# Fetching a head's output weights by eight indirect DMAs of GpSimd in place of one DMA of SyncE

### What is the reference?

```python
q = jnp.einsum('bsd,hpd->bhsp', x, q_w.reshape(H, P, D))          # H = 8, P = 128, D = 256
k = jnp.einsum('bsd,hpd->bhsp', x, k_w.reshape(H, P, D))
xv = jnp.einsum('bsd,hedp->bshep', x, v_w.reshape(H, E, D, P))    # E = 8
v = jnp.einsum('bshep,bshe->bhsp', xv, gate_v)
att = jax.nn.softmax(jnp.einsum('bhqp,bhkp->bhqk', q, k) * SCALE, axis=-1)
ctx = jnp.einsum('bhqk,bhkp->bqhp', att, v)
weighted = ctx[:, :, :, None, :] * gate_o[..., None]
out = jnp.einsum('bshep,hepd->bsd', weighted, o_w.reshape(H, E, P, D))
```

### What was edited?

The table of output weights is seen as rows of 256 floats, one for each head, expert and input channel. A tile `o_rows` keeps on the chip the row numbers of the present head, one column for each expert, and a full step of 1024 is added to it once a head. GpSimd issues, at the top of a head, one indirect DMA for each expert, which fetches the 128 rows that a column names. A multiply of one column (`o_gate`) stands ahead of the eight. The fetch of the first head and that of every other head waits for the same split of the value weights as before.

```diff
-        o_src = L0_ffn_o_w.rearrange("e p d -> p e d")
+        o_table = L0_ffn_o_w.rearrange("e p d -> (e p) d")
+        o_rows = sb(sh, "o_rows", [P, E], I32)
+        o_gate = sb(sh, "o_gate", [P, 1])
+        o_step = sb(sh, "o_step", [P, E], I32)
+        rows_done = sem("rows_done")
...
-                    sp.wait_ge(v_split, h + 1)
-                    sp.dma_start(raw_o, o_src[:, bass.ds(h * E, E), :]).then_inc(wo_in, 16)
...
+                nc.gpsimd.iota(o_rows[:, :], pattern=[[P, E]], base=0, channel_multiplier=1).then_inc(rows_done, 1)
+                nc.gpsimd.iota(o_step[:, :], pattern=[[0, E]], base=E * P, channel_multiplier=0).then_inc(rows_done, 1)
+
+                def load_o(h):
+
+                    pool.wait_ge(v_split, h + 1)
+                    pool.wait_ge(rows_done, h + 2)
+                    nc.gpsimd.tensor_tensor(o_gate[:, :], ones[:, :], ones[:, :], ALU.mult)
+                    for e in range(E):
+                        nc.gpsimd.indirect_dma_start(
+                            out=raw_o[:, e, :], out_offset=None, in_=o_table,
+                            in_offset=bass.IndirectOffsetOnAxis(ap=o_rows[:, e:e + 1], axis=0)).then_inc(wo_in, 16)
+
                 def split_o_hi(h):
 
-                    pool.wait_ge(wo_in, h * 16 + 16)
+                    pool.wait_ge(wo_in, h * (16 * E) + 16 * E)
+                    nc.gpsimd.tensor_tensor(o_rows[:, :], o_rows[:, :], o_step[:, :], ALU.add).then_inc(rows_done, 1)
                     pool.wait_ge(out_ready, START + h * (B * OH))
...
                 def head(h, last):
 
+                    load_o(h)
                     merge_values(h, 0, range(TB - 1))
                     split_o_hi(h)
                     merge_values(h, 0, [TB - 1])
```

### Where does the old version spend its time?

One profiled execution on the slowest core, in us unless ns is written; L12 is line 12 of the kernel. 1 busy time (PEld: TensorE's weight loads), 2 busy tenths in 40 slices (PEclk: granted clock), 3 DMA queues, 4 the chain that ended last, 5 costly groups with the idle time before them and its releaser, 6 DMA issues. The chain is left out here.

```text
span 1572.7 us, 22781 instructions
## 1 busy us (share of the span) xinstructions
PE 1467.2 (93%) x7026; PEld 1221.0 (78%) x7026; DVE 1073.1 (68%) x2106; ACT 738.5 (47%) x1578; POOL 605.8 (39%) x736
## 2 busy tenths in 40 slices
PE   7299999999999999999999999999999999978899
PEld 6277878787878788787878787878787878866788
DVE  5857676767676767667676767676767676768962
ACT  4035454545454545454544545454545454644453
POOL 3414344353534353517243533444353534161500
PEclk9599999999999999999999999999999999997899
DMA  6111010100010010101010101010100000010000
GB/s 181 30 34 28 1 34 2 27 0 27 8 27 0 0 35 0 27 0 34 1 27 0 34 1 27 0 34 1 27 0 27 1 22 5 0 55 10 1 28 28
DMA packets 42758, 32.41 MB, mean 21 GB/s; under 512 B 3205, under 2 KB 41381, under 8 KB 42661
## 3 DMA queue, kind: packets, MB, share of 16 engines
q1 hardware_dynamic: 42660, 31.50, 6.9%
HBM read 27.27 MB, written 4.19 MB: 20 GB/s over the span
## 5 line engine op out<-in xcount | busy, mean ns | idle before, releaser
L661 POOL TENSOR_TENSOR acc<-acc,part_o 128x256 f32<-128x256 f32 x384 | 284.7, 741 | 209.2 <-DVE part_o L1019 189.1
L959 DVE SCALAR_TENSOR_TENSOR part_v<-pair,gate_v,part_v 128x128 f32<-128x128 f32 x640 | 181.3, 344 | 163.3 <-ACT part_v L857 163.3
L648 POOL TENSOR_TENSOR val<-part_v 128x128 f32<-128x128 f32 x128 | 58.7, 458 | 547.1 <-DVE part_v L959 547.1
L981 DVE TENSOR_TENSOR attnT_lo<-turn,attnT_hi 128x512 fp32r<-128x512 f32 x256 | 174.0, 689 | 90.6 <-ACT attnT_hi L875 89.8
L857 ACT ACTIVATE part_v<-pair,gate_v 128x128 f32<-128x128 f32 x384 | 116.2, 365 | 246.2 <-PE pair L729 244.4
L875 ACT ACTIVATE attnT_hi<-turn 128x512 fp32r<-128x512 f32 x256 | 151.2, 598 | 156.2 <-PE turn L767 152.8
L1019 DVE SCALAR_TENSOR_TENSOR part_o<-pair,gate_on,part_o 128x256 f32<-128x256 f32 x368 | 153.0, 478 | 53.0 <-ACT part_o L895 52.4
L783 PE MATMUL ctxp<-attnT_hi,val_hi 128*128 128x512 f32 x256 | 128.4, 502 | 41.2 <-DVE val_lo L970 41.2
L767 PEld LDWEIGHTS turn<-ident,attn 128*128 128x128 f32 x1024 | 134.0, 147 | 36.8 <-issue 4.8
L767 PE MATMUL turn<-ident,attn 128*128 128x128 f32 x1024 | 159.3, 283 | 0.0
L729 PE MATMUL pair<-wv_hi,yT_hi 128*128 128x512 f32 x512 | 159.2, 392 | 0.0
(11 more groups left out here) (217 smaller groups left out, 3076.4 us busy)
## 6 DMA issues: line engine op xcount, KB each, us to landing
raw<-in_L_ffn_v_w_dram SPq DMA_DIRECT2D x16, 512.0 KB, 5.1
raw<-in_L_ffn_o_w_dram SPq DMA_DIRECT2D x8, 1024.0 KB, 5.6
acc<-in_x_dram SPq DMA_DIRECT2D x4, 512.0 KB, 5.6
wqkT_scratch<-wqkT SPq DMA_DIRECT2D x4, 512.0 KB, 3.6
wqk<-wqkT_scratch SPq DMA_DIRECT2D x8, 256.0 KB, 2.7
out_dram<-acc SPq DMA_DIRECT2D x4, 512.0 KB, 2.9
qk_raw<-in_L_ffn_q_w_dram SPq DMA_DIRECT2D x1, 1024.0 KB, 9.4
qk_raw<-in_L_ffn_k_w_dram SPq DMA_DIRECT2D x1, 1024.0 KB, 11.9
```

What stands on the lines that cost most here:

```text
L648: nc.gpsimd.tensor_tensor(val[:, t, :], a0, a1, ALU.add).then_inc(val_chain, 1)
L661: ins = nc.gpsimd.tensor_tensor(row, row, part_o[:, n % RING, j, :], ALU.add)
L959: ins = nc.vector.scalar_tensor_tensor(out=part_v[:, n % RING, j, :], in0=value_banks(t)[:, e * P:(e + 1) * P], scalar=gate_v[:, n, e:e + ...
L981: nc.vector.tensor_tensor(attnT_lo[:, u % PT, :], bank_of(turn, n), f32(attnT_hi[:, u % PT, :]), ALU.subtract).then_inc(turn_done, 1)
```

### How long did it take before?

| | before |
|---|---|
| median of 3 runs | 1570.93 us (1569.89 to 1577.09) |
| span of the profiled execution | 1572.7 us (its only recorded time) |
| TensorE busy | 1467.2 us, 93% |
| VectorE busy | 1073.1 us, 68% |
| ScalarE busy | 738.5 us, 47% |
| GpSimd busy | 605.8 us, 39% |
| data moved | 32.41 MB, mean 21 GB/s |

### Faster or slower?

Change in run time: +0.4%.

| | before | after |
|---|---|---|
| median | 1569.48 us (18 runs, 1564.97 to 1577.09) | 1576.21 us (18 runs, 1571.02 to 1579.72) |
| ratio to before | 1 | 1.004, 95% interval 1.0028 to 1.0053 |
| span of the profiled execution | 1572.7 us | 1576.0 us (timed at 1577.78 us) |
| TensorE busy | 1467.2 us | 1465.7 us |
| GpSimd busy | 605.8 us | 669.6 us |

The change makes the kernel 0.4% slower, which is 6.3 us of 1569.48 us, with an interval of 4.4 to 8.3 us (the two medians as they stand are 6.73 us apart). It lies within the half per cent, though the interval's upper end is just over it, and within the range that was forecast.

A forecast was written before the change was run, and what follows sets the result against it. The prediction took TensorE to bound the attention part, busy 93% of the span. With GpSimd's issues hidden and weights landing before the split, the sum was 0 to 1 us: 1571.5 us, 8 times in 10 within 1567 to 1590.

The forecast's parts named there:

- the half per cent: Whole kernel: time within 0.5% of before, chance 0.70; slower by over 0.5% 0.27, faster by over 0.5% 0.03.
- the issues are hidden in the head's start: Head's start on GpSimd: eight indirect issues at 1 to 1.6 us, 8 to 13 us a head, a guess, delay nothing.
- ring of three partial tiles: ScalarE at a head's start: needs GpSimd's first merge only before its fourth tile's values, at about 600.07 us.
- the room: GpSimd at a head's start: 15.7 us (599.08 - 583.38) before anything waits, 1.96 us for each of eight issues.
- TensorE works without a gap at a head's start: Head's start: projection, value and score matmuls follow each other without a gap; TensorE busy 93% of the span.
- the weights land in time: Output weights in a head: land at about 603 us, by the present DMA's 5.6 us, before the split at 615.13.
- The sum is a change of 0 to 1 us: Whole kernel: SyncE's lost issue costs nothing, GpSimd's added work stays hidden, so the change is 0 to 1 us.
- The strongest way to slower: Each of eight heads: 2.4 us issues take 19.2 us, 3.5 us over, stalling TensorE: 28 us, 1599 us; no separate chance.

### Why the prediction came out near the time and still missed a term

**The main cause: at the end of the attention block GpSimd's drain takes 6.079 us in place of 0.824 us, 0.082 us more for each of the 64 DMAs that GpSimd has issued, and every engine waits for it at the block's barrier.** TensorE's gap there grows from 4.06 to 9.32 us, 5.26 us of the 6.3 us (4.4 to 8.3) that the kernel lost. With one drain of GpSimd added in the last head, where it idles for 15 us anyway, and everything else as in the change, the block's drain was 0.824 us again and the kernel took 1570.22 us, a ratio of 1.0007 (0.9995 to 1.0018) to before. The remaining 1 us lies within the intervals and isn't attributed. What GpSimd does with the DMAs in its drain no trace shows; that the drain's length goes by their number is shown.

**That the issues are hidden in the head's start: right, and for the reason given.** The forecast found 15.7 us that GpSimd may spend before ScalarE needs a slot of the ring of three partial tiles, and guessed 8 to 13 us for the eight issues. They took 10.2 us, 1.25 us a step (0.95 us of work and 0.30 us between them). Seven heads took 1162.69 us, against 1162.60 us before, and ScalarE waited for GpSimd in none. With sixteen issues in a head, about 20 us, ScalarE's fourth tile did wait for GpSimd's merge in seven of the eight heads, 4.56 us longer than usual in the fourth, and the kernel took 1605.71 us in its one run. So the room was real, and where the forecast put it. That TensorE works without a gap at a head's start, which the forecast took from the busy share of the whole span, is also so: from 584 to 616 us the trace before has it busy for 32.00 of 32 us.

**That the weights land in time: right.** The last lands about 20 us before the split starts (596 against 615.71 us). The forecast's landing at about 603 us was too late a guess, without effect.

**The step that failed: "The sum is a change of 0 to 1 us."** The sum had only what a head repeats. It had no term for what the new work leaves for the end of the block, where GpSimd's drain stands in front of a barrier of all engines. Measured, that term is 5.26 us. With it the sum is 5 to 6 us, and the most likely time would have been near 1576 us in place of 1571.5 us. The time was within the range of 1567 to 1590 us, and 0.4% is within the half per cent that had the largest chance, but that was luck: the one way to slower that the forecast named was issues that overrun the room, and a cost of 0.082 us for each DMA, which the forecast didn't know of, happened to stay small at 64 of them.

**The strongest way to slower, an issue of 2.4 us that overruns the room in each head, did not occur.** An issue took 1.25 us, about half of that.

**What the experiments ruled out.** A loss spread over the heads: the seven heads above. A fixed price for any use of GpSimd's DMAs: with the indirect DMAs in the last head alone, 8 of them, the drain was 1.507 us and the kernel took 1570.81 us (ratio 1.0009, 0.9993 to 1.0025). A price by rows or bytes, or for indirect DMAs alone: with one plain DMA of GpSimd of 1 MB a head, again 8 in all, the drain was 1.505 us and the kernel took 1570.55 us (ratio 1.0004, 0.9991 to 1.0017).

**On the clock,** the profiled executions differ in one place: the granted clock in the stretch from 1284 to 1304 us was 0.83 of full speed (2.4 GHz) before and 1.00 after, and the eighth head took 2.53 us less. With the drain added it was 0.83 again, and with the indirect DMAs in the last head alone 0.91, all with the same eight issues in that head, so the issues don't explain it. That is why the two profiled spans differ by 3.3 us only, while the gap alone is 5.26 us.

### What carries over to other kernels?

Work moved onto an engine with slack has two prices: the issue, which the ring behind it can hide, and what stays for the engine's next drain, which a barrier shows to all engines. So look at the rows of the blocks' ends as well as at those of the loop. If GpSimd must issue many DMAs, use few large ones (8 in place of 64 left 0.68 us and not 5.26 us), or drain once where GpSimd idles anyway. A sum of what a loop repeats, as the forecast's was, can't find this term.

### What did the runs show of the hardware?

- GpSimd's drain took 0.824 us with no DMA issued since the drain before it (0.7 us of which the last merge still ran), and 0.082 to 0.085 us more for each DMA that it had issued since the last drain: 1.507 us after 8 indirect ones, 1.505 us after 8 plain ones of 1 MB, 6.079 us after 64, all of them landed more than 100 us earlier.
- With 128 indirect DMAs the 114th was preceded by a pause of 3.44 us in place of 0.30 us, and the drain at the end took only 2.077 us (one run).
- An indirect DMA of 128 rows held GpSimd for 0.95 us, with rows of 1 KB as with rows of 512 B (0.94 us), and a plain DMA of 1024 rows, 1 MB, for 0.94 us. Their landings came 2.7, 2.5 and 6.1 us after the issue.
